# Loading attention's first rows ahead, a three-pass tile list, and TensorE's expert tiles written out

## The edit

Attention's begin: the buffers of the first quad are placed outside the memory of the scan, and the rows that the first four blocks finished are loaded while the last block still runs; the remaining rows are loaded after the last stores, the gauge's after a semaphore of their own. The second quad's moments and norms move one step earlier. The tile list gets a pass more: rows of sequences 16 to 23 come ahead of those of 24 to 31, and quads 4 and 5 are read back and added between late tiles. TensorE's loop over tiles 28 to 67 is written out with constant tile numbers.

```diff
+        MORE = 3 * NB // 4
+        MORE_DONE = 2 * MORE * T // 128 + NX - 1
+        MORE_READ = MORE_DONE + 8
+        READ_AT = {**{HALF_READ + 2 * q: q for q in range(HALF // 4)},
+                   **{MORE_READ + 2 * (q - HALF // 4): q for q in range(HALF // 4, MORE // 4)}}
+        ADD_AT = {k + 4: q for k, q in READ_AT.items()}
+        STORE_AT = {HALF_READ + 12 + 2 * q: q for q in range(HALF // 4)}
...
-                     product=(-12, -4, 0, 3, 6, 9, 12, 16), moments=(-10, -2, 1, 4, 7, 10, 14, 18),
-                     norms=(-9, -1, 2, 5, 8, 11, 15, 19), turned=(-8, -1, 3, 6, 9, 12, 16, 20),
+                     product=(-12, -4, 0, 3, 6, 9, 12, 16), moments=(-10, -3, 1, 4, 7, 10, 14, 18),
+                     norms=(-9, -2, 2, 5, 8, 11, 15, 19), turned=(-8, -1, 3, 6, 9, 12, 16, 20),
...
-            for first, end in zip(LAST, LAST[1:]):
+            def gauge_rows(first, end):
+
                 sp.wait_ge(s_gauge, STEPS - ROWS + end)
-                if first < LAST[2]:
-                    sp.wait_ge(s_copied, copied(BLKS - 1, end))
-                store_rows(sp, BLKS - 1, first, end, linear=(first < LAST[2]))
-            for c in range(BLKS):
+                store_rows(sp, BLKS - 1, first, end, linear=False, last=True)
+
+            def linear_rows(first, end):
+
+                sp.wait_ge(s_copied, copied(BLKS - 1, end))
+                store_rows(sp, BLKS - 1, first, end, gauge=False)
+
+            DONE = (BLKS - 1) * ROWS - SKEW
+
+            def rows_of_first(dst, src, d, done):
+
+                lo, hi = ((0, DONE) if done else (DONE, T)) if d == 0 else ((T - DONE, T) if done else (0, T - DONE))
+                return dst[lo:hi], src[d, 0:4, lo:hi, :].rearrange("b i j -> i b j")
+
+            gauge_rows(LAST[0], LAST[1])
+            linear_rows(LAST[0], LAST[1])
+            sp.wait_ge(s_lst[BLKS - 2], stored[BLKS - 2])
+            for d, gauge, linear in ((0, h0q[0], xf), (1, gb[0], xb)):
+                sp.dma_start(*rows_of_first(gauge, g_dram, d, True)).then_inc(s_ldq[0], 16)
+                sp.dma_start(*rows_of_first(linear, x_dram, d, True)).then_inc(s_ldx, 16)
+            gauge_rows(LAST[1], LAST[2])
+            linear_rows(LAST[1], LAST[2])
+            gauge_rows(LAST[2], LAST[3])
+            gauge_rows(LAST[3], LAST[4])
+            for c in range(BLKS - 1):
                 sp.wait_ge(s_lst[c], stored[c])
+            sp.wait_ge(s_glst, stored[BLKS - 1])
+            for d, gauge in ((0, h0q[0]), (1, gb[0])):
+                sp.dma_start(*rows_of_first(gauge, g_dram, d, False)).then_inc(s_ldq[0], 16)
+            sp.wait_ge(s_lst[BLKS - 1], stored[BLKS - 1])
+            for d, linear in ((0, xf), (1, xb)):
+                sp.dma_start(*rows_of_first(linear, x_dram, d, False)).then_inc(s_ldx, 16)
...
             rows_back(TILES)
-            for q in range(NQ // 2, NQ):
+            for q in range(MORE // 4, NQ):
                 read_back(q)
-            for q in range(NQ // 2, NQ):
+            for q in range(HALF // 4, NQ):
                 store_out(q)
...
-            with pe.Fori(UNROLLED, ROUNDS_END, 8) as t:
-                pe_tiles(t, 8)
-            pe_tiles(ROUNDS_END, TILES - ROUNDS_END + 2)
+            pe_tiles(UNROLLED, TILES - UNROLLED + 2)
...
                 n = BACK['weights'][q] + k
-                if n < NB:
+                if n < NB - 4:
                     pool.wait_ge(s_ptp, n + 1)
...
+            def more_tiles():
+
+                dve.wait_ge(s_rkc, MORE // 4)
+                link(V_.tensor_tensor(counts, run[:, MORE // 4, :], region_sb[:], ALU.subtract))
+                link(V_.tensor_scalar(tili[:, 2, NX:2 * NX], counts, 127.0, None, ALU.add))
+                link(V_.tensor_single_scalar(tili[:, 2, 2 * NX:3 * NX], tili[:, 2, NX:2 * NX], 7, ALU.arith_shift_right))
+                V_.tensor_copy(begin[:, 2 * NX:3 * NX], tili[:, 2, 2 * NX:3 * NX])
+                link(V_.tensor_copy(upto[:, NX:2 * NX], tili[:, 2, 2 * NX:3 * NX]))
...
-                tile_experts(EARLY, TILES - EARLY, 2 * NX, end2[:])
+                tile_experts(EARLY, TILES - EARLY, 3 * NX, end2[:], past2)
...
-                tile_jumps(jump2[:], TILES - EARLY, 2 * NX)
+                tile_jumps(jump2[:], TILES - EARLY, 3 * NX, past2)
...
-                if (k - HALF_READ - 4) % 2 == 0 and 0 <= (k - HALF_READ - 4) // 2 < NQ // 2:
-                    add_rows((k - HALF_READ - 4) // 2)
-            for q in range(NQ // 2, NQ):
+                if k in ADD_AT:
+                    add_rows(ADD_AT[k])
+            for q in range(MORE // 4, NQ):
                 add_rows(q)
```

More of the change, by code:

```diff
@@ L59, in tower @@
         TABLE_AT, PADS_AT = HALF + 13, 17
-        ROUNDS_END = UNROLLED + (TILES - UNROLLED) // 8 * 8
         ROW = E + 2
@@ L161, in parts_of @@
             return hi[:, e, :], lo[:, e, :], staged
[L165 to L168, removed]
+        h0q1 = sb("h0q1", [T, 4, T])
+        gb1 = sb("gb1", [T, 4, T])
         stage = [sb(f"stage{k}", [128, F]) for k in range(2)]
@@ L180, in tower @@
         sq = [sb(f"sq{k}", [128, 1024]) for k in range(3)]
-        pt = [sb(f"pt{k}", [128, 1024]) for k in range(2)]
+        both_pt = sb("pt", [128, 2048])
+        pt = [both_pt[:, 1024 * k:1024 * k + 1024] for k in range(2)]
         qk_hi = sb("qk_hi", [128, 128], fr)
@@ L190, in tower @@
         pay = [sb(f"pay{k}", [128, 4, 2, ROW]) for k in range(3)]
+        h0q = [sb("h0q0", [T, 4, T]), h0q1]
+        gb = [sb("gb0", [T, 4, T]), gb1]
+        xf = sb("xf", [T, 4, T])
+        xb = sb("xb", [T, 4, T])
         st6 = sb("st6", [128, 4, 6])
@@ L212, in tower @@
         tilf = sb("tilf", [128, 2, TILES])
[L213 to L219, removed]
+        past1 = sb("past1", [128, EARLY * NX])
+        past2 = both_pt
+        ones24 = sb("ones24", [128, 3 * NX])
+        upto = sb("upto", [128, 3 * NX])
+        begin = sb("begin", [128, 3 * NX])
+        jump2 = sb("jump2", [128, 3 * NX])
+        size2 = sb("size2", [128, 3 * NX])
+        end2 = sb("end2", [128, 3 * NX])
         xrow = [stage[k // 2][:, ROW * (k % 2):ROW * (k % 2) + ROW] for k in range(4)]
@@ L260, in tower @@
         s_lst = [sem(f"s_lst{c}") for c in range(BLKS)]
+        s_glst = sem("s_glst")
         s_zm = sem("s_zm")
@@ L469, in each, with store_rows @@
             return bass.AP(tensor=a.tensor, offset=a.offset, ap=[a.ap[0], [0, n], a.ap[1]])
-        def store_rows(eng, c, first, end, gauge=True, linear=True):
+        def store_rows(eng, c, first, end, gauge=True, linear=True, last=False):
             for h in range(2):
@@ L482, in store_rows @@
                     if gauge:
-                        eng.dma_start(lane_rows(g_dram, d, h, lo, hi), rows).then_inc(s_lst[c], 16)
+                        eng.dma_start(lane_rows(g_dram, d, h, lo, hi), rows).then_inc(s_glst if last else s_lst[c], 16)
                     if linear:
@@ L494, in copied @@
             return 4 * i + sum(a < rows for a in PARTS[i][:-1])
-        stored = [128] * (BLKS - 1) + [64 * sum(max(span(BLKS - 1, h)[0], (BLKS - 1) * ROWS + a)
+        stored = [128] * (BLKS - 1) + [32 * sum(max(span(BLKS - 1, h)[0], (BLKS - 1) * ROWS + a)
                                                 < min(span(BLKS - 1, h)[1], (BLKS - 1) * ROWS + b)
@@ L538, in _ @@
                 store_rows(sp, c, 0, ROWS)
-            for first, end in zip(LAST, LAST[1:]):
+            def gauge_rows(first, end):
                 sp.wait_ge(s_gauge, STEPS - ROWS + end)
-                if first < LAST[2]:
-                    sp.wait_ge(s_copied, copied(BLKS - 1, end))
-                store_rows(sp, BLKS - 1, first, end, linear=(first < LAST[2]))
-            for c in range(BLKS):
-                sp.wait_ge(s_lst[c], stored[c])
+                store_rows(sp, BLKS - 1, first, end, linear=False, last=True)
[17 more added lines that the diff above has]
+            for c in range(BLKS - 1):
+                sp.wait_ge(s_lst[c], stored[c])
+            sp.wait_ge(s_glst, stored[BLKS - 1])
[4 more added lines that the diff above has]
+                sp.dma_start(*rows_of_first(linear, x_dram, d, False)).then_inc(s_ldx, 16)
             sp.wait_ge(s_zm, 2)
             def load_gauge(q):
+                if q == 0:
+                    return
                 need(sp, s_xn, q - 1)
@@ L639, in _ @@
                 load(k, k % 4)
[L640 to L645, removed]
+                if k in (HALF_READ, MORE_READ):
+                    rows_back(HALF_DONE if k == HALF_READ else MORE_DONE)
+                if k in READ_AT:
+                    read_back(READ_AT[k])
+                if k in STORE_AT:
+                    store_out(STORE_AT[k])
             rows_back(TILES)
-            for q in range(NQ // 2, NQ):
+            for q in range(MORE // 4, NQ):
                 read_back(q)
-            for q in range(NQ // 2, NQ):
+            for q in range(HALF // 4, NQ):
                 store_out(q)
@@ L1213, in _ @@
```

(35 more changed lines are left out.)

## What the kernel has to compute

```python
B, T, E = 32, 128, 128                 # sequences, positions, width
# 1. token alignment: gradient of a soft Needleman-Wunsch score
theta = einsum('bid,bjd->bij', zx, zy)             # zx, zy: embedded tokens
aln = vmap(grad(nw_value, argnums=0))(theta, A)    # scan over rows, forwards and backwards
# 2. attention on the alignment, 8 heads of 16
xn = layernorm(layernorm(h)); Q, K = per-head dot products of xn; V = per-head matrices
P = softmax(-(Q[..., None] - K[..., None, :])**2 / 4)
h = h + (P @ V).reshape(B, T, E) @ Wm + layernorm(h)
# 3. experts: each of the 4096 rows goes to its 2 best of 8
x = layernorm(h); w = softmax(top-2 gate logits)
y = sum over the 2 experts e of w_e * ((silu(x @ W[e]) * (x @ V[e])) @ W2[e])
out = h + y
```

## Where the time went without the edit

| what | before |
|---|---|
| time, median of 3 runs | 647.51 us (645.47 to 648.78) |
| profiled execution: its time | 651.78 us |
| profiled execution: its span | 649.9 us |
| TensorE matmul busy | 379.6 us (58%) |
| VectorE busy | 435.7 us (67%) |
| ScalarE busy | 398.9 us (61%) |
| GpSimd busy | 336.1 us (52%) |

### Profiler output for the unedited kernel

The page is one execution under the profiler, slowest core; times in us unless marked ns, Lnnn a source line. Parts: engine busy times, 40 slices in busy tenths (PEclk is TensorE's granted clock), DMA queues, the critical chain, the costliest instruction groups (busy, mean ns, idle before and its releaser), DMA issues.

```text
span 649.9 us, 13314 instructions
## 1 busy us (share of the span) xinstructions
PE 379.6 (58%) x3169; PEld 310.8 (48%) x3170; DVE 435.7 (67%) x1506; ACT 398.9 (61%) x1174; POOL 336.1 (52%) x510
## 2 busy tenths in 40 slices
PE   3300000000002687867878975888899999999980
PEld 2200000000001465645656764777788888888870
DVE  4499999999937578999988674655553333354323
ACT  3266666666713697886988783454466666666650
POOL 1097979797912556553555531253677633333330
PEclk9999999999999987788787886989899999999995
DMA  5269954132654342327001001121132211423207
GB/s 112 50 138 180 153 110 96 33 74 51 115 139 129 97 131 67 109 81 204 14 23 34 30 27 34 26 58 43 59 100 79 67 45 43 141 76 85 64 16 194
DMA packets 113265, 54.08 MB, mean 83 GB/s; under 512 B 57089, under 2 KB 108929, under 8 KB 113048
## 3 DMA queue, kind: packets, MB, share of 16 engines
q1 hardware_dynamic: 104802, 44.02, 28.9%
q0 software_dynamic: 4320, 8.47, 3.9%
q10 hardware_dynamic: 4080, 0.89, 0.7%
HBM read 29.61 MB, written 24.19 MB: 83 GB/s over the span
## 4 chain that ended last, share of the span: by engine, by line
PE 38%; DVE 26%; issue 11%; ACT 9%; DMA 6%; POOL 6%; SPq 2%; ACTq 0%; POOLq 0%; DVEq 0%
PE ps L847 10%; PE ps L657 6%; PE ps L658 5%; PE ps L659 5%; DVE D L1382 5%; PE ps L837 5%; ACT sq L1067 4%; POOL D L1201 3%; DVE D L1370 3%; DVE D L1392 2%; DVE ps L1361 2%; DMA D<-in_tok_x 2%; ACT sq L1060 2%; DVE mn L1515 1%; POOL D L1193 1%
## 5 line engine op out<-in xcount | busy, mean ns | idle before, releaser
L1690 DVE TENSOR_TENSOR sq<-sq,ps 128x512 f32<-128x512 f32 x71 | 48.8, 687 | 124.9 <-ACT sq L1105 104.3
L1277 POOL DMA_INDIRECT y_dram<-ybuf,dest x71 | 70.1, 987 | 92.9 <-ACT ybuf L1119 70.3
L1234 POOL DMA_INDIRECT xd_dram<-pay,slot x64 | 63.2, 988 | 71.6 <-ACT sq L1105 25.3
L1201 POOL TENSOR_TENSOR D<-D 128x256 f32<-128x256 f32 x130 | 95.2, 734 | 0.0
L700 PE MATMUL ps<-zdiag,ones_f 32*128 32x32 f32 x2 | 0.6, 406 | 161.0 <-DVE zdiag L1438 161.0
L847 PE MATMUL ps<-wdn,xnt 128*128 x568 | 77.0, 279 | 2.7 <-issue 1.7
L1067 ACT ACTIVATE sq<-sq,mn 128x128 f32<-128x128 f32 x256 | 78.0, 393 | 0.0
L700 PEld LDWEIGHTS ps<-zdiag,ones_f 32*128 32x128 f32 x2 | 0.5, 306 | 161.3 <-DVE zdiag L1438 161.3
L847 PEld LDWEIGHTS ps<-wdn,xnt 128*128 128x128 f32 x568 | 69.9, 194 | 5.6 <-issue 5.6
L1105 ACT ACTIVATE sq<-ps 128x512 f32<-128x512 f32 x71 | 42.5, 599 | 38.6 <-PE ps L659 38.6
L1193 POOL TENSOR_TENSOR D<-D 128x64 f32<-128x64 f32 x130 | 39.9, 307 | 47.1 <-DVE D L1382 46.3
(11 more groups left out here) (231 smaller groups left out, 1097.3 us busy)
## 6 DMA issues: line engine op xcount, KB each, us to landing
stage<-xd_dram SPq DMA_DIRECT2D x71, 65.0 KB
D<-th_dram SPq DMA_DIRECT2D x14, 208.0 KB, 5.0
g_dram<-D SPq DMA_DIRECT2D x14, 208.0 KB, 4.6
x_dram<-D SPq DMA_DIRECT2D x14, 208.0 KB, 4.6
h0q<-g_dram SPq DMA_DIRECT2D x8, 256.0 KB, 3.2
gb<-g_dram SPq DMA_DIRECT2D x8, 256.0 KB, 3.7
xf<-x_dram SPq DMA_DIRECT2D x8, 256.0 KB, 3.5
xb<-x_dram SPq DMA_DIRECT2D x8, 256.0 KB, 4.3
```

The costliest lines, as they stand in the source:

```text
L1201: pool.tensor_tensor(C3[:, k, :, :].rearrange("p (r d) c -> p r d c", d=2), bass.AP(tensor=m.tensor, offset=m.offset, ap=[m.ap[0], [H + 1, ...
L1234: pool.indirect_dma_start(xd_dram, bass.IndirectOffsetOnAxis(slot[:, q, j, k:k + 1], 0), pay[q % 3][:, k, j, :], None).then_inc(s_sc[2 * k ...
L1277: pool.indirect_dma_start(y_dram, bass.IndirectOffsetOnAxis(dest[:, w:w + 1], 0), yrow[w], None, bounds_check=2 * NB * T - 1, oob_is_err=F ...
L1690: V_.tensor_tensor(hid[c % 2], act_up[c % 2], ps[:, 4, :], ALU.mult).then_inc(s_hid, 1)
```

## A guess before measuring

The prediction took the chain that ended last as the bound, with savings at three places adding up: 3.8 + 1.5 + 4.5 + 2.8 - 1.0 = 11.6 us, giving 636 us, 630 to 643 in 8 of 10 cases.

## On the chip

New time over old: 0.9805, so faster.

The kernel after the change takes 636.79 us in the median of ten runs (632.3 to 638.68), the kernel before 649.2 us (645.47 to 652.48) beside it. The ratio is 0.9805 with a 95% interval of 0.9773 to 0.9838, that is 12.7 us less (10.5 to 14.7, of 649.2).

A forecast was written before the change was run, and what follows sets the result against it.

The forecast's parts named there:

- The wait for the first quad's rows: Attention's begin: only 26 of 128 rows remain to load, so the product starts near 188.7 instead of 192.49, gaining 3.8 us.
- The second quad's norms: Attention's begin: the second quad's moments move into VectorE's 1.81 us wait ahead of the first minimum, gaining 1.5 us.
- attention behind is paced by its own engines: Attention after its begin: paced by its own engines, so the shift was expected to reach the experts; no separate size.
- The loop's boundaries: Late tiles on TensorE: about 0.8 us for each of some six loop boundaries; written out, 4.5 us gained.
- The tail: Tail: with two quads left, the last quad's sum begins near 642.5 instead of 645.76; 2.8 us gained after store overlap.
- The longer list: VectorE beside the first tiles: 1.5 times the elements and five small operations more, 1 us lost.
- a written-out stream of TensorE that stalls: Rival, TensorE's instruction fetch: over 0.3 us lost in each of 43 tiles, ending near 651 us; slower had chance 0.04.
- a list that comes late for tile 25: Rival, tile list: late, costing over 0.3 us in each of 43 tiles, ending near 651 us; slower had chance 0.04.

## Looking back

### Why the prediction was right

Forecast were 636 us out of 647.51, 11.6 us less; measured were 636.79 us out of 649.2, ratio 0.9805 (0.9773 to 0.9838), 12.7 us less. The main cause is a sum of waits on one chain, and attention's begin is its largest part: with the rows loaded ahead and the second quad's norms a step sooner, and nothing else, the kernel took 644.14 us beside 650.59, a ratio of 0.9895 (0.9866 to 0.9924), 6.8 us of the 12.7. TensorE's tiles written out alone are next, with a ratio of 0.9915 (0.9882 to 0.9947) and 4.4 us between tile 28 and tile 70 in the trace. In what follows a square is ScalarE's first step of one of attention's 32 sequences, and a silu its first step of one of the experts' tiles. Term by term:

- The wait for the first quad's rows was put at 3.8 us, the product of the linear rows starting near 188.7. With the rows loaded ahead alone the first square came 3.16 us sooner, and in the whole change the product started at 189.05 instead of 192.49. VectorE's wait of 2.73 us for the linear rows is gone. Its wait for the gauge rows hardly shrank (3.76 to 3.35 us), because one round trip stays whatever is left to load, and because the last gauge store ends later, at 185.44 instead of 184.65: SyncE, which issues all these transfers in order, comes to the last six stores at 181.49 instead of 180.13. The load of the last 26 rows stands on the chain with 1.92 us. The Trainium skill's page DMA: Bandwidth & Descriptors, section Anatomy of one DMA — SWDGE (gpsimd) path, gives a fixed cost of about 2.0 us, whatever the size, for a transfer issued by GpSimd; this one of 52 KB was issued by SyncE, and its 1.92 us, data included, is near that.
- The second quad's norms were put at 1.5 us. Alone they brought 2.25 us at the eighth square and held it to the last tile (2.44): VectorE's wait of 1.81 us ahead of the first minimum was filled, and TensorE's turn of the second quad's tokens, behind which the third sequence's distances stand in order, started at 209.89 instead of 213.46. The term was too small by 0.8 us.
- That attention behind is paced by its own engines, so that the shift reaches the experts, held: with both parts of the begin 5.31 us at the eighth square were 6.57 at the last tile. Some more gain than forecast arises on the way, at TensorE's clock between the ninth and tenth square, which stood at 1.00 in all three executions with the rows loaded ahead and at 0.58 to 0.77 in the five without; net of what was given back just ahead of it, that is 1.3 to 1.5 us from the sixth to the twelfth square. Why the earlier begin does it was not isolated. With both parts of the begin 1.1 us were lost again between the last square and tile 28, a stretch in which two executions of the unchanged kernel differ by 1.9 us.
- The loop's boundaries were put at 4.5 us (six of 0.8 us each would be 4.8); written out alone, tile 28 to tile 70 went from 124.80 to 120.37 us, 4.4.
- The tail was put at 2.8 us; from the last silu to the end it went from 22.99 to 20.59 us in the whole change (2.4) and to 19.96 with the third pass of the tile list alone (3.0). The 0.6 us between these two were not isolated: the first sum of the tail starts 13.86 us behind the last silu in the whole change and 13.09 with the third pass alone.
- The longer list was put at 1 us lost. It lost 2.2 to 2.4 us between the silus of tiles 10 and 21, and this term is the one that was badly mis-sized. VectorE was already busy 3.13 to 3.15 of 3.25 us in each of the two tiles beside which it makes the list's passes, so the time that the passes add, 1.0 and 0.8 us, all reaches `xcol_lo`, a small operation of VectorE behind them for which TensorE's next tile waits.

With 0.6 us that the third pass alone gained in the late tiles, these stretches of the traces add up to 3.2 + 1.4 + 2.3 + 4.4 + 0.6 + 2.4 - 2.2 = 12.1 us, within the timed 10.5 to 14.7. The list's loss, 1.2 us more than forecast, and the begin's surplus, 1.6 us, nearly cancelled, so the sum came nearer than its terms; that part is luck.

The prediction also named two ways in which the gain could be eaten, a written-out stream of TensorE that stalls and a list that comes late for tile 25, either at over 0.3 us in each of 43 tiles. Neither came: from tile 28 to tile 70 a tile takes 2.85 us against 2.97 before, and tile 21 to tile 28 take 19.93 us against 20.10.

The span of the two traces differs by 16.6 us, and 3.6 of these arise in four sequences of attention (25th to 29th square) that ran at a mean granted clock of 0.91 instead of 0.71; the unchanged kernel ran them at 0.71 and, in another execution, at 0.92 and in 2.8 us less. So most of that is not the change's.

The third pass is worth the least: its tail and its list nearly cancel in the trace (1.2 us gained), 3.3 us (1.4 to 5.2) by the time.

Open remains that the four parts, each timed alone, add up to 20 us by their ratios (6.6, 4.6, 5.5 and 3.3), more than the 12.7 of all together; the differences of their medians add up to 15.4. All four were compared with the same 23 runs of the kernel before, so an offset in those would count four times. The kernel not changed at all came out at a ratio of 0.9987 (0.9963 to 1.0012), which leaves room for an offset of up to 2.4 us but does not show one, and it was compared on another chip with 17 other runs. The two parts of the begin together (6.8) took less off than their single timings (6.6 and 4.6) say, also on that other chip. That the parts hinder each other is not excluded; in the traces only the 0.6 us of the tail could be that, beside the steps that vary with the execution. One line of the change, which takes away a wait of GpSimd ahead of the scatters of the fourth quad, is in none of the runs of parts; the traces leave some 0.3 us for it in the four sequences from the 25th square on, and nothing in the three behind them, which took 14.2 us in all eight executions.

### What to carry to other kernels

Price a part by the wait it removes, at the place where it removes it, and then follow one marker (the first instruction of each round) down both traces: a shift that stays constant belongs to the part, and a step far from anything that was touched is to be looked for in a second execution of the unchanged kernel. An engine that has spare time over the whole span (VectorE was busy 67% of it) may have none in the stretch where its work is lengthened, so read its idle time there, and look which small operation, needed by the bottleneck, stands right behind the lengthened one in order. Rows that are finished early can be loaded while the last are still being computed, but the last store and one round trip remain; here the last store ended 0.8 us later once loads were issued ahead of it.

### What the runs showed of the hardware that was not expected

One kernel, not changed, ran the same 210 matmuls of four sequences in 23.31 us at a mean granted clock of 0.71 and, in another execution, in 20.55 us at 0.92; its last tile came 4.12 us sooner. The clock has two levels, 1.2 and 2.4 GHz, and the means are mixes of them: a group of eight transposes takes 1.94 us at the lower one (granted clock 0.50 over the groups at 248.82 and 236.78 below) and 1.06 us at the upper one (1.00 over the group at 243.23). In the trace before, such a slow group stands at 248.82, behind 1.82 us of idle TensorE, one pair of distances and 0.56 us more of idle time; in that after, at 236.78, behind 2.71 us of idle time:

```profile
247.35 0.92 PE L727 MATMUL ps<-kx,qs 32*128 32x512 f32 x2 [1.82 <-POOL kx L1257]
248.82 1.94 PE L750 MATMUL ps<-eye_sb,sq 128*128 128x128 f32 x8 [0.56 <-DVE pt L1521]
```

```profile
236.78 1.94 PE L793 MATMUL ps<-eye_sb,sq 128*128 128x128 f32 x8 [2.71 <-ACT ont L1122]
...
243.23 1.06 PE L793 MATMUL ps<-eye_sb,sq 128*128 128x128 f32 x8 [0.74 <-DVE pt L1563]
```

The first fence is the kernel before, the second the kernel after, both timelines of TensorE. The Trainium skill, page TensorE: Matmul & The Clock Gate, section What's actually happening, says that the number of slow matmuls at a kernel's start varies from run to run in one kernel. No run here was read at the kernel's start; the two executions of the unchanged kernel show the like in its middle. Both slow groups above stand behind idle time of TensorE, which the change moved.
